# Dense gathered tiles with pairs of tile and expert, and two attention chunks given out alone

## The diff under test

Rows are put into slots densely, without empty slots between experts: 16 tiles are gathered and transposed per route, and 23 pairs of tile and expert are multiplied. A pair's results for rows of other experts go to the spread's empty rows. Transposed tiles of both batches stay in SBUF (32 of them in place of a ring of 3). TensorE reads the number of the tile of each pair into a register, as it did and does with the expert. The tables that give the source row, destination row, expert and tile are worked out anew by VectorE. The write of zeros into the scratch is gone. In the first attention, chunks 3 and 6 are given out with no tile beside them: three half stages are put in one place. The load of the results stands two tiles earlier in SyncE's queue inside a run.

```diff
-NT = TOPK * SEQ // P + E - 1
+TILES = TOPK * SEQ // P
+NT = TILES + E - 1
...
+LONE = (3, 6)
...
                 if k < STAGES and (part == 0 or k != HALVES) and (part == 1 or k not in ALONE):
-                    beside[i, part] = [lambda k=k: stages(b, k, k + 1)]
-                    k += 1
+                    n = 3 if b == 0 and k in [HALVES + 2 * c for c in LONE] else 1
+                    beside[i, part] = [lambda k=k, n=n: stages(b, k, k + n)]
+                    k += n
...
-            sp.wait_ge(S["zero_w"], 1)
-            for b in range(BATCH):
-                sp.dma_start(rows_scr[b][ROWS_ID:ROWS_ID + P], zeros[:, :]).then_inc(S["zeroed"], 16)
...
-            at = [(s + 1) * NT + 4 + W_RING for s in range(BATCH)]
+            at = [(s + 1) * NT + BACK - 3 + W_RING for s in range(BATCH)]
...
             def fetch(n0, n1):
...
+                    if j >= TILES:
+                        continue
+                    m = s * TILES + j
...
-                    if n >= RING:
-                        g.wait_ge(S["xt_tr"], n - RING + 1)
-                    g.indirect_dma_start(xs[:, n % RING, :], None, rows_scr[b],
+                    if m >= RING:
+                        g.wait_ge(S["xt_tr"], m - RING + 1)
+                    g.indirect_dma_start(xs[:, m % RING, :], None, rows_scr[b],
...
                         for c in range(HC):
                             ins = pe.matmul(up_bank[:, c * P:(c + 1) * P], w_up[:, n % W_RING, w, c * P:(c + 1) * P],
-                                            xs_t[:, n % XT_RING, :], start=True, stop=True)
+                                            xs_t[:, bass.ds(tile[i], 1), :], start=True, stop=True)
...
-            def load_expert(i, n):
+            def load_pair(i, n):
                 s, j = divmod(n, NT)
+                tile[i] = pe.value_load(tile_i[0:1, s % BATCH, j:j + 1], min_val=0, max_val=BATCH * TILES - 1)
                 expert[i] = pe.value_load(expert_i[0:1, s % BATCH, j:j + 1], min_val=0, max_val=E - 1)
...
-            def turn_x(m):
+            def turn_x(n):
+                s, j = divmod(n, NT)
+                if j >= TILES:
+                    return
+                m = s * TILES + j
...
             def place_c(s):
-                link(v.tensor_tensor(at_tile[:, :, :], c_["tiles"].unsqueeze(1).to_broadcast([P, PAIRS, NT]),
-                                     slot_tile[:, :].unsqueeze(2).to_broadcast([P, PAIRS, NT]), ALU.is_equal))
+                for one_hot, tiles, at in ((at_tile, TILES, slot_tile), (at_pair, NT, slot_pair)):
+                    ins = v.tensor_tensor(one_hot[:, :, :], c_["tiles"][:, 0:tiles].unsqueeze(1).to_broadcast([P, PAIRS, tiles]),
+                                          at[:, :].unsqueeze(2).to_broadcast([P, PAIRS, tiles]), ALU.is_equal)
+                link(ins)
+                v.tensor_scalar(ids[:, :, 0:TILES], at_tile[:, :, :], c_["id_tile"], None, ALU.mult)
+                v.tensor_tensor(ids[:, :, TILES:2 * TILES], at_tile[:, :, :],
+                                c_["row_lane"].unsqueeze(2).to_broadcast([P, PAIRS, TILES]), ALU.mult)
                 for w, part in enumerate((tile_diff[:, :], lane_diff[:, :])):
-                    v.tensor_tensor(at_tile_id[:, :, w, :], at_tile[:, :, :],
+                    v.tensor_tensor(ids[:, :, 2 * TILES + w * NT:2 * TILES + (w + 1) * NT], at_pair[:, :, :],
                                     part.unsqueeze(2).to_broadcast([P, PAIRS, NT]), ALU.mult)
...
             def place_e(s):
-                link(v.scalar_tensor_tensor(row_diff[:, :], row_parts[:, 0:NT], float(P), row_parts[:, NT:], ALU.mult, ALU.add))
-                link(v.tensor_tensor(row_i[:, b, :], row_diff[:, :], c_["empty"], ALU.add))
-                v.tensor_scalar(row_from[:, b, :], row_i[:, b, :], c_["empty"][:, 0:1], None, ALU.min).then_inc(S["row_ok"], 1)
+                v.scalar_tensor_tensor(row_from[:, b, :], row_parts[:, 0:TILES], float(P), row_parts[:, TILES:2 * TILES],
+                                       ALU.mult, ALU.add).then_inc(S["row_ok"], 1)
```

More of the change, by code:

```diff
@@ L42 @@
 LEAD = 6
-XT_RING = 3
 W_RING = 4
@@ L72, in constants @@
         "row_tile": (r[:, None] * PAIRS) // P - PAIRS,
+        "id_tile": (r[:, None] * PAIRS) // P,
         "row_lane": (r[:, None] * PAIRS) % P + np.arange(PAIRS).reshape(TB, TOPK).T.reshape(-1)[None, :],
@@ L208, in macaron @@
     rows_scr, y_scr = ([nc.dram_tensor(f"{n}_scr{b}", [ROWS_ID + tiles * P, D], F32).ap() for b in range(BATCH)]
-                       for n, tiles in (("rows", 1), ("y", NT)))
+                       for n, tiles in (("rows", 0), ("y", NT)))
     rows_tok, y_tok = ([a[0:ROWS_ID].rearrange("(p r) d -> p (r d)", p=P) for a in scr] for scr in (rows_scr, y_scr))
@@ L265, in macaron @@
         tiles_f = sb("tiles_f", [P, E])
-        tile_end = sb("tile_end", [P, E])
+        counts = sb("counts", [P, E])
+        count_end = sb("count_end", [P, E])
         slot0 = sb("slot0", [P, E])
+        pair_end = sb("pair_end", [P, E])
         slot_of = sb("slot_of", [P, TB, E])
@@ L273, in macaron @@
         expert_f = sb("expert_f", [P, NT])
+        tile_f = sb("tile_f", [P, NT])
         slot_i = sb("slot_i", [P, PAIRS], I32)
@@ L276, in macaron @@
         slot_tile = sb("slot_tile", [P, PAIRS])
+        slot_pair = sb("slot_pair", [P, PAIRS])
         slot_lane = sb("slot_lane", [P, PAIRS])
@@ L280, in macaron @@
         at_lane = sb("at_lane", [P, PAIRS, P], BF16)
-        at_tile = sb("at_tile", [P, PAIRS, NT], BF16)
-        at_tile_id = sb("at_tile_id", [P, PAIRS, 2, NT], BF16)
-        row_parts = sb("row_parts", [P, 2 * NT])
+        at_tile = sb("at_tile", [P, PAIRS, TILES], BF16)
+        at_pair = sb("at_pair", [P, PAIRS, NT], BF16)
+        ids = sb("ids", [P, PAIRS, 2 * TILES + 2 * NT], BF16)
+        row_parts = sb("row_parts", [P, 2 * TILES + 2 * NT])
         row_diff = sb("row_diff", [P, NT])
         row_i = sb("row_i", [P, BATCH, NT], I32)
-        row_from = sb("row_from", [P, BATCH, NT], I32)
+        row_from = sb("row_from", [P, BATCH, TILES], I32)
         expert_i = sb("expert_i", [P, BATCH, NT], I32)
+        tile_i = sb("tile_i", [P, BATCH, NT], I32)
         rows = sb("rows", [P, BATCH, TB, TOPK, D])
@@ L293, in macaron @@
         hid = sb("hid", [P, 2, HC * P])
-        xs_t = sb("xs_t", [P, XT_RING, P])
+        xs_t = sb("xs_t", [P, BATCH * TILES, P])
         y_sb = sb("y_sb", [P, BATCH, NT, D])
@@ L319, in macaron @@
         SECOND_LOGITS = YT
-        ROW_IDS = bank[4][:, TB * E:TB * E + 2 * NT]
+        ROW_IDS = bank[4][:, TB * E:TB * E + 2 * TILES + 2 * NT]
         PARTS = YT[:, D:D + 2 * H * VW]
-        names = """consts_in gate_in bias_in down_w_in attn_w_in zero_w zeroed fixed score_ok lane_ok lanes_ok ids_ok row_ok gate_tr gate_ok
+        names = """consts_in gate_in bias_in down_w_in attn_w_in zero_w fixed score_ok lane_ok lanes_ok ids_ok row_ok spread_ok gate_tr gate_ok
             logits_ok shifted_ok expo_ok picked_ok rank_ok
@@ L432, in fetch @@
                     b = s % BATCH
+                    if j >= TILES:
+                        continue
+                    m = s * TILES + j
                     if j == 0:
-                        g.wait_ge(S["zeroed"], 16 * BATCH)
                         g.wait_ge(S["row_ok"], s + 1)
                         g.wait_ge(rows_out[b], 16 * 2 * (s // BATCH + 1))
-                    if n >= RING:
-                        g.wait_ge(S["xt_tr"], n - RING + 1)
-                    g.indirect_dma_start(xs[:, n % RING, :], None, rows_scr[b],
-                                         bass.IndirectOffsetOnAxis(ap=row_from[:, b, j:j + 1], axis=0)).then_inc(xs_in[n % RING], 16)
+                    if m >= RING:
+                        g.wait_ge(S["xt_tr"], m - RING + 1)
+                    g.indirect_dma_start(xs[:, m % RING, :], None, rows_scr[b],
+                                         bass.IndirectOffsetOnAxis(ap=row_from[:, b, j:j + 1], axis=0)).then_inc(xs_in[m % RING], 16)
             def spread_y(n):
@@ L445, in spread_y @@
                 b = s % BATCH
+                if j == 0:
+                    g.wait_ge(S["spread_ok"], s + 1)
                 g.wait_ge(S["ysb_ok"], n + 1)
@@ L552, in row_ids @@
                         pe.wait_ge(S["lanes_ok"], PAIRS * s + i + HALF)
-                    ins = pe.matmul(ROW_IDS, at_lane[:, i, :], at_tile_id[:, i].rearrange("p w j -> p (w j)"),
+                    ins = pe.matmul(ROW_IDS, at_lane[:, i, :], ids[:, i, :],
                                     start=i == 0, stop=i == PAIRS - 1)
@@ L557, in _ @@
             used = {"y": 0, "parts": 0}
-            expert = {}
+            expert, tile = {}, {}
             def up(r, i):
@@ L569, in up @@
                         pe.wait_ge(S["expert_ok"], s + 1)
-                        load_expert(i, n)
-                    pe.wait_ge(S["xt_ok"], n + 1)
+                        load_pair(i, n)
```

(38 more changed lines are left out.)

## The program it belongs to

```python
x = x + 0.5 * ffn(layernorm(x), gate_w, expert_bias, w1, w2, w3)
x = x + attn(layernorm(x), wq, wk, wv, wo)
x = x + 0.5 * ffn(layernorm(x), gate_w, expert_bias, w1, w2, w3)

# ffn: softmax over 8 experts, the best two of scores + bias, then
order = argsort(sel_flat, stable=True)             # 2048 rows per batch, by expert
routed = xf[order // 2] * top_scores[order][:, None]
# per expert e, on its own rows:
h = silu(routed @ w1[e]) * (routed @ w3[e])        # 128 -> 352
out = h @ w2[e]                                    # 352 -> 128, added back to its token
# attn: 16 heads of 8, RoPE, relu(q), relu(k), causal linear attention:
out = (Q . cumsum(K v)) / (Q . cumsum(K) + 1e-6) @ wo
```

## Baseline

| | |
|---|---|
| time, median of 3 | 390.1 us (389.94 to 390.4) |
| the profiled execution's own time, its span | 391.23 us, 389.4 us |
| busy: TensorE, VectorE, GpSimd, ScalarE | 317.6 us (82%), 219.5 (56%), 241.0 (62%), 147.7 (38%) |
| share of the chain that ended last: TensorE, GpSimd, VectorE, DMA | 39%, 20%, 15%, 13% |
| gathers of GpSimd (L439) | 92, 976 ns each |
| spreads of GpSimd (L447) | 92, 993 ns each |
| a tile on TensorE at full clock, pieces of the chain: up L576, down L604, transpose L588 | 1.34 us, 0.67 us, 0.11 us |
| 189 to 200 us: busy TensorE, VectorE | 6.89 of 11 us, 9.97 of 11 us |
| 200 to 210 us: busy TensorE, granted clock | 2.76 of 10 us, 0.50 |

### Profiler output for the unedited kernel

One profiled execution on the slowest core, in us unless ns is written; L12 is line 12 of the kernel. 1 busy time (PEld: TensorE's weight loads), 2 busy tenths in 40 slices (PEclk: granted clock), 3 DMA queues, 4 the chain that ended last, 5 costly groups with the idle time before them and its releaser, 6 DMA issues.

```text
span 389.4 us, 8183 instructions
## 1 busy us (share of the span) xinstructions
PE 317.6 (82%) x2281; PEld 283.6 (73%) x2281; DVE 219.5 (56%) x808; ACT 147.7 (38%) x435; POOL 241.0 (62%) x237
## 2 busy tenths in 40 slices
PE   2546999999787999998854799998896899898770
PEld 2445989998676888877743687887785799798760
DVE  6771783222192898975684658888749522521213
ACT  2462565443323323223651333232256354343320
POOL 3216677777786777782228386868664477777730
PEclk9999999999968999999975889999999999999985
DMA  7627787776661322223038423232335586976605
GB/s 211 132 108 207 209 257 249 208 218 187 194 228 60 101 69 85 76 85 90 20 130 287 134 67 89 64 90 66 103 108 168 185 238 189 314 209 189 192 33 162
DMA packets 44201, 58.52 MB, mean 150 GB/s; under 512 B 6776, under 2 KB 38016, under 8 KB 44160
## 3 DMA queue, kind: packets, MB, share of 16 engines
q1 hardware_dynamic: 36832, 41.22, 36.2%
q0 software_dynamic: 5888, 12.07, 9.9%
q10 hardware_dynamic: 1440, 4.72, 3.3%
HBM read 46.58 MB, written 11.40 MB: 149 GB/s over the span
## 4 chain that ended last, share of the span: by engine, by line
PE 39%; POOL 20%; DVE 15%; DMA 13%; issue 7%; ACT 4%; SPq 1%; ACTq 0%; POOLq 0%; DVEq 0%
PE bank L576 14%; PE bank L604 9%; POOL xs L439 7%; POOL kv L470 7%; PE bank L636 6%; DMA xs<-rows_scr,row_from 6%; POOL y_scr L447 6%; DMA y_scr<-y_sb,row_i 2%; DMA back<-y_scr 2%; PE bank L588 2%; DVE at_lane L1006 2%; PE bank L521 2%; PE bank L532 2%; DVE hid L1032 2%; DMA consts_sb<-consts 1%
## 5 line engine op out<-in xcount | busy, mean ns | idle before, releaser
L576 PE MATMUL bank<-xs_t,w_up 128*128 128x128 f32 x1104 | 150.6, 288 | 9.5 <-DVE hid L1032 5.5
L576 PEld LDWEIGHTS bank<-xs_t,w_up 128*128 128x128 f32 x1104 | 140.1, 202 | 17.5 <-DVE hid L1032 6.6
L447 POOL DMA_INDIRECT y_scr<-y_sb,row_i x92 | 91.3, 993 | 53.3 <-ACT y_sb L779 34.7
L439 POOL DMA_INDIRECT xs<-rows_scr,row_from x92 | 89.8, 976 | 48.0 <-issue 22.4
L1032 DVE TENSOR_TENSOR hid<-silu,bank 128x384 f32<-128x384 f32 x92 | 50.7, 551 | 93.4 <-PE bank L576 88.6
L604 PE MATMUL bank<-w_sb,hid 128*128 x552 | 82.1, 287 | 3.9 <-DVE own L1107 1.8
L604 PEld LDWEIGHTS bank<-w_sb,hid 128*128 128x128 f32 x552 | 72.0, 199 | 7.4 <-issue 5.8
L767 ACT ACTIVATE silu<-bank 128x384 f32<-128x384 f32 x92 | 45.1, 490 | 59.9 <-PE bank L576 56.8
L775 ACT ACTIVATE xs_t<-bank 128x128 f32<-128x128 f32 x92 | 25.3, 276 | 48.9 <-PE bank L588 48.8
L636 PE MATMUL bank<-kv,consts_sb 128*128 128x288 f32 x128 | 38.0, 420 | 3.9 <-POOL kv L470 3.6
L779 ACT ACTIVATE y_sb<-bank 128x128 f32<-128x128 f32 x92 | 25.5, 277 | 41.1 <-PE bank L604 39.8
(11 more groups left out here) (103 smaller groups left out, 295.6 us busy)
## 6 DMA issues: line engine op xcount, KB each, us to landing
w_up<-in_L_ffn_w_dram SPq DMA_DIRECT2D x184, 176.0 KB
rows_scr<-rows ACTq DMA_DIRECT2D x8, 512.0 KB, 3.9
back<-y_scr SPq DMA_DIRECT2D x14, 256.0 KB, 4.0
xs<-rows_scr,row_from POOLq DMA_INDIRECT x92
y_scr<-y_sb,row_i POOLq DMA_INDIRECT x92
x_sb<-in_L_attn_x_dram SPq DMA_DIRECT2D x4, 256.0 KB, 4.3
w_sb<-in_L_ffn_w_dram SPq DMA_DIRECT2D x2, 512.0 KB, 7.0
out_dram<-x_sb SPq DMA_DIRECT2D x8, 128.0 KB, 2.5
```

The lines of the kernel that those rows point to most:

```text
L439: g.indirect_dma_start(xs[:, n % RING, :], None, rows_scr[b], bass.IndirectOffsetOnAxis(ap=row_from[:, b, j:j + 1], axis=0)).then_inc(xs_i ...
L447: g.indirect_dma_start(y_scr[b], bass.IndirectOffsetOnAxis(ap=row_i[:, b, j:j + 1], axis=0), y_sb[:, b, j, :], None).then_inc(y_out[b], 16)
L576: ins = pe.matmul(up_bank[:, c * P:(c + 1) * P], w_up[:, n % W_RING, w, c * P:(c + 1) * P], xs_t[:, n % XT_RING, :], start=True, stop=True)
```

## On the chip

Change in run time: +6.1%.

The changed kernel takes 413.1 us (median of 4, 411.0 to 414.7) where the kernel before takes 390.0 (386.9 to 390.4) beside it. The ratio is 1.061, with a 95% interval from 1.053 to 1.068. It is slower by 23 us. The profiled execution took 412.1 us, with a span of 410.2.

A forecast was written before the change was run, and what follows sets the result against it. GpSimd's gathers and spreads were taken to bound the last mixture, other stretches their own chains; minus 5.5, 4, 4.7 and 1, plus 2.4 and 3, gave minus 9.8, from 390.1 to 380.3 us (374.5 to 387 in 8 of 10 cases).

The forecast's parts named there:

- the way to a slower kernel: Second register load ahead of each pair, register in up multiplications' address: 0.2 us per pair, 18 us, about 398; slower 0.08.
- Gather and spread set the pace of the last mixture: Last mixture: GpSimd takes 2.54 us per tile; some seven tiles fall to 2.01, with the cold finish minus 5.5 us.
- The results come back sooner before the first attention: Into the first attention: seven gathers fewer ahead of the last spread, and the load of results earlier; minus 4 us.
- 0.6 us off each of eight chunks: Both attentions, the second only in its last chunks: less gather on the chain, 0.6 us per chunk, minus 4.7 us.
- 28 transposes fewer give 1 us: Where TensorE sets the pace: 28 transposes taken from it give 1 us more gain.
- The lone chunks cost 2.4 us and don't shorten the gap between the runs: First attention: lone chunk 5 us, its tile 2.0 later, 1.2 over both together; plus 2.4 for two, gap not shortened.
- Larger tables cost VectorE 1 us in each of three routings: Three routings that bound the time: larger tables cost VectorE about 1 us in each, plus 3 us.

## Afterwards

### Why the prediction was wrong

The main cause is the added register load on TensorE. The forecast was 380.3 us; it was 413.1. Each pair of tile and expert now needs the number of its tile in a register, beside the number of its expert. The forecast left this register work out of its sum and kept it as the way to a slower kernel, at 0.2 us per pair or 18 us, with a chance of 0.08. It cost 21.2 us, 0.23 per pair: with the tile of each pair fixed at build time the kernel took 391.9 us. With the load back but its number unused it took 405.8, so about 14 us are the load and 7 the register in the address. One more unused load in the kernel before, where nothing else was changed, made it 401.5 from 389.8 us. A load takes TensorE's sequencer 298 + 151 + 18 ns. Two loads hold it for 1.2 us of a pair that needs 2.01 us on the array, and its other steps fill the rest; with them, pairs follow each other at 2.3 to 2.4 us.

The sum, term by term: without the register work and without the lone chunks (the two chunks of the first attention given out with no pair beside them) the change was forecast to gain 12.2 us and gained 8.4. The lone chunks were put at 2.4 us and cost 9.7, the register work at nothing and cost 21.2. The kernel without both took 381.4 us, close to the forecast of 380.3; that is luck, as the forecast had the lone chunks in it.

The steps are read below in that kernel without both, by the start of the product `hid`, which marks the pairs 0 to 91. Its two traces with the kernel before lie 10.9 us apart where the medians lie 8.4, so a step is good to a us or two.

- **Gather and spread set the pace of the last mixture, minus 5.5 us: the mechanism right, the number in part luck.** The last 27 pairs took 62.1 us where they took 67.4 before, minus 5.3. But the last seven alone gained 7.1 (14.2 against 21.3), and the twenty ahead of them lost 1.8, as one of them took 7.9 us: it waited for its weights. SyncE issues these behind the load of the results, which the change had put two tiles earlier; the forecast had counted that move as a gain only. In the changed kernel the whole gain shrank to 1.2, as its TensorE needs 2.3 to 2.4 us per pair.
- **The results come back sooner before the first attention, minus 4: about right.** Up to pair 31, where the first attention starts, the kernel without both costs is 3.8 us ahead. From pair 27 to 31, where the results come back, it gained only 1.2 of them (18.6 against 19.7): there too the next weights stand behind the load of the results and end the wait, 4.16 us after their issue. The changed kernel, then 5.2 us behind, got 3.9 back there.
- **0.6 us off each of eight chunks, minus 4.7: too large.** From pair 31 to 39 the kernel without both costs took 49.4 us against 52.3, minus 2.9, and in the second attention, from pair 48 to 56, 51.9 against 52.2, minus 0.3. The gather's 0.97 us lay on the chain of these chunks, but TensorE itself was busy in 25.28 of the 26 us from 139 to 165 before, so there was little to gain behind it.
- **28 transposes fewer give 1 us: about right where TensorE sets the pace.** Pairs without a transpose took 2.01 us in place of 2.12.
- **The lone chunks cost 2.4 us and don't shorten the gap between the runs: right in direction, mis-sized.** They cost 9.7 us: with them beside pairs again the kernel took 403.4. A lone chunk was put at 5 us, and the pair freed by it at 2.0 where chunk and pair had been 5.8, so that 3.8 of the 5 come back. The first half was nearly right: the two lone chunks lengthened pairs 34 to 37 from 20.5 to 31.8 us, 5.7 each, as TensorE waits for VectorE's products in one. But a chunk with its pair takes 6.8 (a third of the 20.5), so that a pair beside a chunk adds only 1.2 us to it, and the change took two pairs out of that place. Of the 7.6 us that were to come back, 4.1 did: the eight pairs that follow stand beside chunks and routing and took 4.7 us each, not 2.0. And the gap became 3.0 us longer. The last pair before it now ran at half the clock, 3.23 us for its up products, and the next weights landed 5.68 us after issue instead of 3.67. That the landing was slower because gathers and loads of results were under way with it is only argued.
- **Larger tables cost VectorE 1 us in each of three routings, plus 3: about right in size.** In the kernel without both costs the pairs around the routings, 4 to 10, 42 to 45 and 59 to 64, took 1.7, 0.5 and 1.8 us more than before, 3.9 in all. That it is the tables isn't shown: no run changed them alone.

The step that failed is the first look at TensorE: it counted the array's work, one transpose less, and not the sequencer's. The record was there in the trace of before: the load of the expert number at 302 ns, with 151 and 18 ns of register instructions, 92 times, and the load done just 0.5 us ahead of the group that follows. One more load of 0.6 us doesn't fit into that.

### What to carry to other kernels

Budget the sequencer of an engine as you budget its array: in this loop of 2.0 us per step, one register load from SBUF was 0.6 us of TensorE's sequencer, and as the lead ahead of the array was shorter than that, a second load showed in the time of every step. Before a step is moved away from a stretch of waits, look at how much of it is hidden there: here a pair added 1.2 us beside a chunk, and where it was put instead it cost more. When a transfer moves to an earlier place in a queue, look at what now stands behind it. A change with several parts wants its parts timed singly: here a gain of 8.4 us was hidden under two losses of 21.2 and 9.7.

### What the runs showed of the hardware

- A register load from SBUF on TensorE's sequencer is 298 to 303 ns, and 0.6 us from one load to the next with its two register instructions (151 and 18 ns). None of this counts as busy time. It shows as "issue" ahead of the next multiplication, 6.8 us in all, and in groups whose first multiplication takes 0.37 us in place of 0.27, so that 12 take 1.60 us in place of 1.50.
- A load whose number nothing uses is paid for too: 13.9 us for 92 in the changed kernel (0.15 us each), 11.7 us in the kernel before (0.13 each).
- A register in the address of the moving operand is one instruction of 51 ns for the 12 up multiplications of a pair (92 records), and cost about 7 us over 92 pairs.
- Loading the number one pair earlier saved 2.7 of these 21 us, little more than the spread of the runs.
- A wait for weights can stand in the profile as "issue": 4.26 us of it in the kernel without look-up and lone chunks, where the sequencer stood 4.82 us at the semaphore of these weights.
